# Splitting the sum loads and late weight loads of a mixture-of-experts kernel, hosting a seventh scatter tile, and giving two closing tiles to TensorE

### What is the reference?

```python
def _route(xf, router_w, correction_bias):
    logits = xf @ router_w.T
    scores = jax.nn.sigmoid(logits)
    ...
    _, tidx = jax.lax.top_k(masked, K)                 # K = 8 of 64 experts
    tw = jnp.take_along_axis(scores, tidx, axis=1)
    tw = tw / (tw.sum(-1, keepdims=True) + 1e-20)
    return (tidx, tw * SCALE)                          # SCALE = 2.5
...
combine = jnp.zeros((T, E), xf.dtype).at[jnp.arange(T)[:, None], tidx].add(tw.astype(xf.dtype))
def body(acc, ew):
    wu, wd, c = ew
    return (acc + c[:, None] * (relu2(xf @ wu) @ wd), None)      # wu 256x128, wd 128x256
routed, _ = jax.lax.scan(body, jnp.zeros_like(xf), (up_w, down_w, combine.T))
shared = relu2(xf @ shared_up_w) @ shared_down_w
return (routed + shared).reshape(B, S, Hd)
...
h = h + _L0_attn_ref(_layernorm(h, axis=-1), ...)
h = h + _L0_ffn_ref(_layernorm(h, axis=-1), ...)
```

### What was edited?

- `HOSTED` goes from 6 to 7: tile 5's scatters are issued piece by piece in the attention stage's slots, tile 6's at its end.
- The weights of the 24 late experts come in 24 loads of 256 KB (2 experts each) over bodies 1 to 3, where they came in 12 loads of 512 KB over bodies 1 and 2.
- The token weights `w8` (136 small operations of VectorE, `weigh`) are made in bodies 1 to 9 of the loop, two a page, instead of ahead of the loop; VectorE's bodies 1 to 12 are unrolled for it.
- In bodies 13 to 23 a tile's result rows are loaded in eight parts of 128 KB, one behind each page's load, where one load of 1 MB came behind the eight page loads of a body (bodies 12 to 23). Tile 11's parts come behind the loop's last page loads.
- Behind the loop, tiles 14 and 15 are not summed by VectorE: ScalarE makes 16 diagonal matrices (identity times a token weight), TensorE multiplies each with its result rows into one PSUM accumulation per tile, and VectorE adds the two sums to `acc`. The other tiles' results are stored first.

```diff
@@ -71,7 +71,7 @@
     ys = nc.dram_tensor("y_rows", [YR, D], F32, kind="Internal").ap()
     head_dram = nc.dram_tensor("head_scratch", [2, 2, NG, HG, 2, HS, 4, S], F32, kind="Internal").ap()
     STAGED = 3
-    HOSTED = 6
+    HOSTED = 7
     POOL_C2 = 10
 
     NTI = PAGES
@@ -769,7 +769,7 @@
             sp.wait_ge(pages_out, 16 * FILLS)
             sp.wait_ge(small_in, 16 * (2 + STAGED))
             for k in range(XB):
-                sp.wait_ge(xc_out[k], 16 * TOPK * (HOSTED // XB))
+                sp.wait_ge(xc_out[k], 16 * TOPK * len(range(k, HOSTED, XB)))
 
         @block.gpsimd
         def _(pool):
@@ -1566,7 +1566,7 @@
         r = xc0[:, (2 + WB) * D:(2 + WB) * D + 2 * P].rearrange("p (u n) -> p u n", u=2)
         IN_LOOP = NTI // 2 // UB
         LATE = NX - 24
-        LQ = 4
+        LQ = 2
         FIRST = NX - LATE
         late_at = [0]
 
@@ -1591,24 +1591,38 @@
             k = t - IN_LOOP
             return wres[:, TOPK * D * k:TOPK * D * (k + 1)]
 
+        MIX_AT = TOPK * D * (NT - IN_LOOP)
         w_of = wres[:, :].rearrange("p (e n) -> p e n", n=WC)
 
...
         xg_in = [sem(f"xg_in{k}") for k in range(UB)]
         y_out = [sem(f"y_out{k}") for k in range(UB)]
-        y_in = [sem(f"y_in{k}") for k in range(2 + NT - IN_LOOP)]
+        y_in = [sem(f"y_in{k}") for k in range(TOPK)]
+        y_rest_in = h2_in
         out_done = sem("out_done")
+        mixw_sb, mixw_0 = shid_sb, (B + 1) * NS
+        mix_ps, mix_ps_0 = sup_ps, (B + 1) * NS
+        mix_sb, mix_0 = sacc_sb, NT
 
         BL, BR, BU, BT = (2, 3, 4, 5), 6, 2, 7
 
         def landed(t):
-            return (y_in[t % 2], 16 * (t // 2 + 1)) if t < IN_LOOP else (y_in[2 + t - IN_LOOP], 16)
+            return y_rest_in[t - IN_LOOP], 3 * 16
 
         def cols_of(t):
             return slice(P * t, P * t + rows[t])
+
+        MIXED = (NT - 3, NT - 2)
+
+        def done_by_dve(t):
+            return t - len([m for m in MIXED if m < t])
+
+        def mix_w(t, j):
+            n = TOPK * (t - MIXED[0]) + j
+            return wres[:, MIX_AT + P * n:MIX_AT + P * (n + 1)]
 
         block = ctx.enter_context(nc.Block())
 
@@ -1641,8 +1655,8 @@
                 sp.dma_start(w_of[:, (a + FIRST) % NX:(z - 1 + FIRST) % NX + 1, DC * I:WC], down_w[a:z].rearrange("e i d -> i e d")).then_inc(landed, 16)
 
             for a in range(0, LATE, 8):
-                load_up(a, a + 8, early_in)
-                load_down(a, a + 8, early_in)
+                load_up(a, a + 8, weights_in)
+                load_down(a, a + 8, weights_in)
 
             sp.wait_ge(xc_sb, 2 * (NT - 1) + 1)
             sp.wait_ge(id_sb, NT + 1)
@@ -1679,18 +1693,28 @@
                     load_rows(k * UB + u, u)
                     if parts < 2 * (NX - LATE) // LQ:
                         a = LATE + LQ * (parts // 2)
-                        (load_up, load_down)[parts % 2](a, a + LQ, late_in)
+                        (load_up, load_down)[parts % 2](a, a + LQ, weights_in)
                         parts += 1
             with sp.Fori(1 + LATE_BODIES, HALF) as k:
                 load_body(k)
-            for k in range(HALF, NB):
-                load_body(k)
-                t = k - HALF
-                if t == 0:
-                    sp.wait_ge(table_sb, 1)
-                if t >= 2:
-                    sp.wait_ge(yacc_sb, TOPK * (t - 1))
-                load_sums(t)
+            def load_sum_part(t, j):
+                sp.dma_start(yin(t)[:, D * j:D * (j + 1)],
+                             ys[P * TOPK * t:P * TOPK * (t + 1), :].rearrange("(p j) d -> p j d", j=TOPK)[:, j, :]
+                             ).then_inc(y_in[j], 16)
+
+            load_body(HALF)
+            sp.wait_ge(ecol_sb, 2)
+            for k in range(HALF + 1, NB):
+                t = k - HALF - 1
+                for u in range(UB):
+                    sp.wait_ge(y_out[u], k * 16)
+                    load_rows(k * UB + u, u)
+                    if t:
+                        sp.wait_ge(yacc_sb, TOPK * (t - 1) + u + 1)
+                    load_sum_part(t, u)
+            for j in range(TOPK):
+                sp.wait_ge(yacc_sb, TOPK * (IN_LOOP - 2) + j + 1)
+                load_sum_part(IN_LOOP - 1, j)
             sp.wait_ge(wst_sb, NTI)
             for u in range(UB):
                 sp.wait_ge(y_out[u], 16 * NB)
@@ -1808,22 +1832,28 @@
 
             act.wait_ge(table_sb, 1)
             act.wait_ge(sdown_ps, NT)
-            act.wait_ge(early_in, 16 * 2 * (LATE // 8))
+            act.wait_ge(weights_in, 16 * 2 * (LATE // 8))
             for i in range(3):
                 stage(i, i)
             rectify(0, 0)
             body(0, True, False)
             with act.Fori(1, LATE // UB - 1) as k:
                 body(k, False, False)
-            act.wait_ge(late_in, 16 * 2 * ((NX - LATE) // LQ))
+            act.wait_ge(weights_in, 16 * 2 * (LATE // 8) + 16 * 2 * ((NX - LATE) // LQ))
             with act.Fori(LATE // UB - 1, NB - 1) as k:
                 body(k, False, False)
             body(NB - 1, False, True)
             act.wait_ge(y_out[UB - 1 - WB], NB * 16)
             take_y(NTI - 1, UB - 1)
 
-            for t in range(NT):
-                act.wait_ge(yacc_sb, TOPK * (t + 1))
+            for t in MIXED:
+                for j in range(TOPK):
+                    nc.scalar.activation(mix_w(t, j), ident[:, :], ACT.Copy, scale=w8[:, t, j:j + 1]).then_inc(mixw_sb, 1)
+            for t in [t for t in range(NT) if t not in MIXED] + list(MIXED):
+                if t in MIXED:
+                    act.wait_ge(mix_sb, mix_0 + t - MIXED[0] + 1)
+                else:
+                    act.wait_ge(yacc_sb, TOPK * (done_by_dve(t) + 1))
                 dst = (out_rows[row0[t]:row0[t] + P, :] if t < NT - 1
                        else out_rows.rearrange("(b t) d -> b t d", b=B)[:, S, :])
                 act.dma_start(dst, acc[0:rows[t], t, :]).then_inc(out_done, 16)
@@ -1849,8 +1879,6 @@
                     row_moments(dve, t)
             for t in range(XT * STAGED, NT):
                 row_norm(dve, group_of[t] + (t == NT - 1), t)
-            weigh(dve, 0)
-
             def add_shared(g):
                 for t in range(*groups[g]):
                     m = rows[t]
@@ -1874,13 +1902,13 @@
             last.then_inc(ecol_sb, 1)
             for g in range(NG2):
                 add_shared(g)
-                if g:
-                    weigh(dve, g)
             add_shared(NG2)
             dve.wait_ge(table_ps, 1)
             link(dve, nc.vector.tensor_scalar(e_all, ps[0:1, BT, 0:PAGES], float(FIRST), None, ALU.add))
             nc.vector.tensor_scalar(table, e_all, NX - 1, None, ALU.bitwise_and).then_inc(table_sb, 1)
 
+            w8_sb = ecol_sb
+
             def take_x(i, u):
                 dve.wait_ge(xt_ps, i + 1)
                 nc.vector.tensor_copy(xgt[:, u % 2, :, :].rearrange("p c n -> p (c n)"), ps[:, u % 2, 0:DC * P]
@@ -1894,8 +1922,10 @@
             def combine(t, j):
                 m = rows[t]
                 if j:
-                    dve.wait_ge(yacc_sb, TOPK * t + j)
-                else:
+                    dve.wait_ge(yacc_sb, TOPK * done_by_dve(t) + j)
+                if t < IN_LOOP:
+                    dve.wait_ge(y_in[j], 16 * (t + 1))
+                elif j == 0:
                     dve.wait_ge(*landed(t))
                 nc.vector.scalar_tensor_tensor(out=acc[0:m, t, :], in0=yin(t)[0:m, D * j:D * (j + 1)],
                                                scalar=w8[0:m, t, j:j + 1], in1=acc[0:m, t, :], op0=ALU.mult,
@@ -1909,23 +1939,47 @@
                         take_x(i + 2, u)
                     if t is not None:
                         combine(t, u)
+                    n = i - UB
+                    if t is None and 0 <= n < NT * TOPK // 2:
+                        op = weigh_some(n)
+                        if n == NT * TOPK // 2 - 1:
+                            link(dve, op)
+                            nc.vector.tensor_scalar(w8, w8, ROUTE_SCALE, None, ALU.mult).then_inc(w8_sb, 1)
+                            dve.wait_ge(w8_sb, 2)
                     if not last or u + 1 < UB:
                         if not first or u >= 1:
                             dve.wait_ge(down_ps, i)
                         square(i + 1, u + 1)
 
+            def weigh_some(n):
+
+                t, j0 = divmod(2 * n, TOPK)
+                for j in (j0, j0 + 1):
+                    last = nc.vector.scalar_tensor_tensor(
+                        out=unused8[:, j, :], in0=sdall[:, t, :], scalar=sd8[:, t, j:j + 1],
+                        in1=cmball[:, t, :], op0=ALU.is_equal, op1=ALU.mult, accum_out=w8[:, t, j:j + 1])
+                return last
+
             dve.wait_ge(table_sb, 1)
+            dve.wait_ge(cmb_sb, NG2)
             take_x(0, 0)
             take_x(1, 1)
             square(0, 0)
             body(0, True, False, None)
-            with dve.Fori(1, HALF + 1) as k:
+            for k in range(1, HALF + 1):
```

(24 more changed lines are left out.)

### Where does the old version spend its time?

One profiled execution on the slowest core, in us unless ns is written; L12 is line 12 of the kernel. 1 busy time (PEld: TensorE's weight loads), 2 busy tenths in 40 slices (PEclk: granted clock), 3 DMA queues, 4 the chain that ended last, 5 costly groups with the idle time before them and its releaser, 6 DMA issues. The chain is left out here.

```text
span 1291.4 us, 22795 instructions
## 1 busy us (share of the span) xinstructions
PE 1034.6 (80%) x6216; PEld 749.7 (58%) x6216; DVE 842.3 (65%) x2345; ACT 739.0 (57%) x2217; POOL 420.2 (33%) x427
## 2 busy tenths in 40 slices
PE   5898888899989899888887675467868999778870
PEld 5647654686555677545664453335546777666660
DVE  3326986766876677868898997373543444556666
ACT  2146766666566666565665773234546777666660
POOL 1000110110120011201203671577745666555560
PEclk8799998899989989998798676768979999989995
DMA  9186435843357424376123230495367566666555
GB/s 213 64 293 233 135 104 182 280 150 118 118 166 257 142 82 138 116 264 232 53 67 118 93 127 17 154 379 183 111 217 223 161 170 188 203 212 204 163 166 196
DMA packets 160005, 215.99 MB, mean 167 GB/s; under 512 B 33662, under 2 KB 113157, under 8 KB 157858
## 3 DMA queue, kind: packets, MB, share of 16 engines
q1 hardware_dynamic: 142210, 178.09, 43.7%
q0 software_dynamic: 15392, 34.72, 7.2%
q10 hardware_dynamic: 2312, 2.10, 0.5%
HBM read 111.95 MB, written 111.23 MB: 173 GB/s over the span
## 5 line engine op out<-in xcount | busy, mean ns | idle before, releaser
L989 ACT ACTIVATE pr<-ps,negm 128x128 f32<-128x128 f32 (+3 forms) x512 | 266.0, 526 | 217.6 <-DVE negm L1247 216.1
L1247 DVE TENSOR_REDUCE negm<-ps 128x2 f32<-128x256 f32 (+3 forms) x256 | 208.9, 816 | 70.3 <-PE ps L1464 69.1
L1729 POOL DMA_INDIRECT y_rows<-dual x192 | 189.8, 988 | 132.3 <-ACT dual L1793 68.6
L1462 PE MATMUL ps<-k,q 128*128 128x128 f32 (+3 forms) x512 | 187.7, 426 | 36.4 <-ACT pr L989 26.9
L812 POOL TENSOR_TENSOR ysq<-y 128x512 f32<-128x512 f32 (+1 forms) x20 | 20.7, 1037 | 522.3 <-DVE y L1177 522.3
L1784 ACT COPY dual<-wres 128x512 f32 x192 | 119.0, 620 | 68.3 <-issue 57.8
L1256 DVE SCALAR_TENSOR_TENSOR pr<-pr,coef 128x128 f32<-128x128 f32 (+3 forms) x256 | 149.6, 585 | 2.3
L1462 PEld LDWEIGHTS ps<-k,q 128*128 128x128 f32 x512 | 109.9, 216 | 65.5 <-ACT pr L989 44.9
L2023 PE MATMUL ps<-dual 128*128 128x256 f32 x384 | 127.1, 414 | 13.9 <-DVE dual L1891 12.1
L1474 PE MATMUL ps<-ident,pr 128*128 128x128 f32 x640 | 126.2, 299 | 5.2 <-ACT att_t L979 3.3
L979 ACT COPY att_t<-ps 128x128 f32<-128x128 f32 (+3 forms) x256 | 111.6, 436 | 32.6 <-PE ps L1490 17.7
(11 more groups left out here) (278 smaller groups left out, 1824.8 us busy)
## 6 DMA issues: line engine op xcount, KB each, us to landing
x_pages<-empty_row SPq DMA_DIRECT2D x48, 544.0 KB, 4.5
dual<-x_pages SPq DMA_DIRECT2D x192, 128.5 KB
head_scratch<-qs SPq DMA_DIRECT2D x32, 512.0 KB, 4.3
head_scratch<-ks SPq DMA_DIRECT2D x32, 512.0 KB, 4.6
q<-head_scratch SPq DMA_DIRECT2D x128, 128.0 KB, 2.8
k<-head_scratch SPq DMA_DIRECT2D x64, 256.0 KB, 3.5
dual<-y_rows SPq DMA_DIRECT2D x12, 1024.0 KB, 5.3
dual<-in_x_dram SPq DMA_DIRECT2D x4, 2048.0 KB, 10.9
```

Source lines behind the costliest of these rows:

```text
L989: e = nc.scalar.activation(pr[:, n % 2, m, po[i]:po[i] + nk], score_view(i)[:, m, :], ACT.Exp, bias=negm[:, n % 2, i, m:m + 1], accum_out= ...
L1247: nc.vector.tensor_reduce(negm[:, n % 2, i, :], score_view(i), AX_X, ALU.max, negate=True).then_inc(max_sb, 1)
L1462: nc.tensor.matmul(dst[:, m, :], q4[:, n % QB, m, P * i:P * (i + 1)], k4[:, n % QB, 0:nk], start=True, stop=False)
L1729: nc.gpsimd.indirect_dma_start(ys[:, :], bass.IndirectOffsetOnAxis(xg[:, u, IDW:IDW + 1].bitcast(U32), 0), y[:, i % WB, :], None, bounds_c ...
```

### How long did it take before?

| what | value |
|---|---|
| median of 3 runs | 1292.64 us (1290.97 to 1295.49) |
| profiled execution, own time | 1293.18 us |
| its span | 1291.4 us |
| PE busy | 1034.6 us (80%) |
| DVE busy | 842.3 us (65%) |
| ACT busy | 739.0 us (57%) |
| POOL busy | 420.2 us (33%) |
| mean granted clock of TensorE | 0.893 |

### What was expected?

It took GpSimd to bound the stage ahead of the loop, and page transfers queued behind large loads to slow the late loop, with no engine full. Gains 9 + 8 + 2 + 5 = 24 us gave 1269 us, range 1255 to 1284.

### Faster or slower?

Change in run time: -2.2%.

| | before | after |
|---|---|---|
| median | 1291.81 us (1289.85 to 1295.49, 4 runs) | 1264.68 us (1261.24 to 1265.19, 4 runs) |
| ratio to before, 95% interval | | 0.9777 (0.9757 to 0.9797) |
| span of the profiled execution | 1291.4 us | 1263.3 us |
| mean granted clock of TensorE | 0.893 | 0.905 |

The account below looks back on a forecast made before the run.

Parts of the forecast that it names:

- term for the loop: Loop stretch with sum loads: eight small loads instead of one large reduce queueing of page loads and stores, 8 us gained.
- term ahead of the loop: Stage before the loop: one tile's scatters, 10.4 us of GpSimd, move into the attention stage; 9 us counted as TensorE limits.
- closing stretch: Behind the loop: 16 of 40 VectorE sums leave; late loads, TensorE's idle clock and ScalarE's copies limit the gain to 5 us.
- sum of bare durations: Behind the loop: 16 VectorE sums fewer and two additions of about 0.45 us more, 7.2 us less before limits.
- pages with the late weights: Loop pages where late expert weights arrive: smoother weight loads bring 2 us.
- token weights in the loop: In the loop: VectorE, at 18 us busy in 40, has room for the token weights.
- strongest counter-case: Loop: 1 KB rows slow page stores and loads 4 us a body, 44 us lost, 16 gained, 1320 us; slower 0.04.

### Why the sum held in total and missed in two of its terms

The kernel went from 1291.8 to 1264.7 us; the forecast was 1269 us (1255 to 1284), 24 us less. The direction and the range were right. Two terms were off, in opposite directions, by 9 and by 4 us, and that the total came so near is in part luck.

**Main cause.** The loop works through 192 pages of rows, eight to a body. In its second half VectorE also sums the pages' results, and the loads of result rows for that were cut from one of 1 MB per eight pages to one of 128 KB per page. That shortened the last 96 pages of the loop from 163.6 to 146.5 us, 17 of the 28 us between the two profiles. With the loads undivided again and all else as changed, these pages took 168.1 us and the kernel 1287.2 us. The large load stood in SyncE's queue ahead of the next page load: TensorE waited up to 3.0 us for that page, and ran the matmuls behind the wait at the lower clock level (1.06 us for a pair that takes 0.67). Of the 15.0 us by which 80 of these pages became shorter, 12.6 are idle time of TensorE and 2.4 busy time, the clock's part included. The Trainium skill, "DMA: Bandwidth & Descriptors", Queues, rings and completion order, says that the descriptors of one queue are consumed in order on each DMA engine. The trace agrees: two page loads issued 0.85 us apart, with a 1 MB load between them, had their packets 3.5 us apart, and the second reached TensorE 6.1 us after its issue. The Trainium skill, "TensorE: Matmul & The Clock Gate", What's actually happening, has the idle engine's clock fall from 2.4 to 1.2 GHz. The trace agrees here as well: the granted clock of the pages with sum loads was 0.94 on the mean before, with 0.64 from 1138 to 1144 us, behind a wait of 3.0 us that ended at 1135.6, and 0.99 after.

**The term for the loop, 8 us forecast, 17 measured.** From one window of 40 us I read that the stretch with large loads does 1.66 us a page against 1.43 without them, worth 21 us in all. Then I took 8 of the 21, arguing that the same bytes must pass. That discount was the error. DMA engines were busy for 61% of that stretch before, so bytes were not what was short; they are 73% busy after, and TensorE is busy for 87% of it instead of 79%. Where the loads stood in the queue was what counted. The window was also a good one of its stage: its mean was 1.72 us a page before (163.6 us from store 97 to store 192), so some 26 us were there to be had, and 1.54 after.

**Small loads are not enough.** With the same eight parts issued back to back, the kernel took 1307.2 us, slower than before: eight issues took 4.0 us, in which no page load could leave, and TensorE's longest wait grew to 4.7 us. Slow page stores are not what made it slow: they landed in 2.4 us, sooner than the 3.2 us of the changed kernel. With two parts at each of four places it took 1271.6 us (150.6 us for the 96 pages). So the parts should be few at any one place. With four parts of 256 KB in 8 KB packets at those places the kernel took 1285.4 us if each part went to 32 neighbouring partitions, and 1277.3 us if it went to every fourth partition; those 96 pages took 162.4 and 156.1 us. What the packets' size does by itself lies between 0 and 6 us and is not settled, nor is the mechanism behind the range of partitions.

**The term ahead of the loop, 9 us forecast, 4.6 measured (120.9 to 116.3 us from the start of the feed-forward stage to the first page store).** In this stage GpSimd scatters tiles of tokens into pages while TensorE computes the shared expert; one tile less is scattered after the change. I took GpSimd's 10.4 us per tile as the gain, and expected the VectorE operations for the token weights, moved from here into the loop, to let the rest of the stage follow. They let it follow by only 2.3 us: from the start of the stage, VectorE's routing of the last image began at 24.5 us before, behind the token weights, and at 22.7 after, when ScalarE's scores arrived, and TensorE's shared expert ended at 107.6 and 105.3 us. Meanwhile ScalarE's copies of tile 12, behind a shared-expert part in its order, kept GpSimd idle for 5.9 us. With the shared-expert parts moved behind the next copies the hole closed (last scatter at 929.8 us instead of 935.4), but the stretch to the first page store fell only by 2.9 us more, to 113.4, since the first page load also waits for TensorE's shared expert, which still ended at 934.4 us. So of the 9 us forecast, 7.5 could be had with TensorE as it was, and the hole took 2.9 of them. The forecast named TensorE's end, 3.4 us before GpSimd's, and did not work out the bound that it sets.

**The other terms.** The closing stretch was forecast at 5 us and gave 4.3; with the two tiles that TensorE now sums back on VectorE it took 29.6 us instead of 25.6 (25.1 to 27.0 in all the kernels with TensorE's sums). The sum of bare durations (7.2 us: 16 sums of VectorE less, two additions more) was not reached: TensorE now ends last, the first half of TensorE's 9.3 us runs at a clock of 0.52, and its data land 10 us after issue. The pages with the late weights were forecast at 2 us and gave 1.7; no run isolates the weights' share in that. The token weights in the loop cost nothing that shows: VectorE is busy 24.6 us in 40 instead of 18.2, and the 64 pages took 91.2 us instead of 92.5. The strongest counter-case, 1 KB rows slowing each page's store, was the reverse of what came: stores landed in 3.2 us instead of 4.4.

### What carries over to other kernels?

When a loop reloads its input from the queue that also carries large transfers, put each large transfer's pieces one by one between the small loads, and do not issue the pieces in a row: the issues alone hold the next load. Size such a change by the rate of a neighbouring stretch of the same loop without the large loads, take its mean over the whole stretch and not one window, and discount it only if the DMA engines are near full in the rows. When work is moved off the busiest engine of a stage, the gain ends at the next engine's last instruction, so read that time first, and look in the order of each helping engine for work that would stand ahead of what the busiest engine waits for.

### What did the runs show of the hardware?

- Eight DMA issues of 128 KB by SyncE in a row took 4.0 us, 0.5 us each; one alone shows 0.43 us (median), as does one of 1 MB. What an issue costs there goes with their number and not with the bytes.
- By the packet records of the pages from store 97 on, 8 KB packets of the sum loads took 382 ns on the mean before, when one load of 1 MB wrote all partitions, and 453 and 458 ns in four loads of 256 KB between page loads; 1 KB packets took 51 to 55 ns, so eight of them take about as long as one large one.
- Two kernels with the same loads and packets, one into 32 neighbouring partitions a load, one into every fourth, had 162.4 and 156.1 us for the same 96 pages. That is three times the spread of this stretch between profiles of kernels that are alike there.
- A wait of 3.0 us of TensorE was followed by 6.7 us of matmuls at the lower clock (granted clock 0.50 from 1135.6 to 1142.3 us), and the eight pages of the wait that is shown took 17.0 us, where the quickest eight with a sum load took 12.3.
